# Pair products with 104 stationary columns instead of 108, in a one-core recommendation tower

## The chip, the cores and the metric

One core of a Trainium2 chip. The metric is the device time of one execution in microseconds: 396.53 us is the median of three runs before the change (395.9 to 397.41).

## What is computed

```python
e = stack([tbl_f[ids[:, f]] for f in range(26)], axis=1)          # 2048 x 26 x 128
combined = concatenate([dense[:, None, :], e], axis=1)            # 27 features
interactions = einsum('bfd,bgd->bfg', combined, combined)
pairs = interactions[:, iu, ju]                                   # triu, k=1: 351 pairs
h = concatenate([dense, pairs, dense], axis=1)                    # 607
h = maximum(h @ W_top1 + b_top1, 0)                               # 512
h = maximum(h @ W_top2 + b_top2, 0)                               # 256
y = h @ W_top3
```

## The kernel before

The batch goes in 8 slabs of two tiles of 128 rows. GpSimd gathers rows of 17 tables (272 indirect DMAs in all) which TensorE transposes; nine tables of 1,000 rows are looked up by one-hot products on TensorE. For each four batch rows, one product has all 27 features of the four (108 columns) stationary and the last 26 (104 columns) moving; its fp32 product appears as two records in the trace. ScalarE copies the products into `stage`, SyncE stores the ones that belong to one batch row to DRAM as `pair_products`, and loads the 351 pairs back with a strided access as three chunks of 117 partitions, pairs on partitions. VectorE splits each chunk into a high and a low part for the first layer. The layers of a slab run during the next slab, but for the last slab, whose store, load and layers stand at the end with nothing to overlap them.

Of the kernel before, what the change touches and what calls it, by code (L numbers as in the profile page):

```python
# [24 lines left out]
FEATURES = SPARSE + 1  # L25
# [17 lines left out]
SLAB = TILE * SLAB_TILES  # L43
SLABS = BATCH // SLAB
GROUP = 4
RIGHT = FEATURES - 1
BLOCK = GROUP * FEATURES
BLOCK_COLS = GROUP * RIGHT
QUARTER = TILE // GROUP
GROUPS = SLAB_TILES * QUARTER  # L50

# [1 line left out]


REACH = FEATURES // 2
PAIR_ROWS = [(RIGHT + 1) * f + k - 1 for f in range(FEATURES - 1) for k in range(1, REACH + 1)]
PAIR_ROWS += list(range(REACH, RIGHT))
PAIR_CHUNK = 9 * REACH
PAIR_CHUNKS = PAIRS // PAIR_CHUNK

# [98 lines left out]
def build(nc, dense_by_slab, ids, ids16, tables, w_inter, w_dense, w2, unit_columns, out):  # L159
    f32, f32r, i32 = mybir.dt.float32, mybir.dt.float32r, mybir.dt.int32  # L160
# [4 lines left out]
    with ExitStack() as ctx:  # L165
# [34 lines left out]
        inter = sb("inter", [PAIR_CHUNK, PAIR_CHUNKS, SLAB], f32)  # L200
# [10 lines left out]
        columns = sb("columns", [128, H1C + 2 * H2C], f32)  # L211
        b1s, b2s, w3s = columns[:, 0:H1C], columns[:, H1C:H1C + H2C], columns[:, H1C + H2C:]
        ident = sb("ident", [128, 128], f32)
        scratch = nc.dram_tensor("pair_products", (FEATURES * RIGHT, SLAB), f32, kind="Internal").ap()

        lookup = [ctx.enter_context(nc.psum_tensor(f"lookup{i}", [128, 512], f32)) for i in range(LOOKUP_BANKS)]
        gram = [ctx.enter_context(nc.psum_tensor(f"gram{i}", [128, 512], f32)) for i in range(GRAM_BANKS)]
# [35 lines left out]
        inter_loaded = [sem(f"inter_loaded{c}") for c in range(PAIR_CHUNKS)]  # L253
# [36 lines left out]
        @block.sync  # L290
        def _(sp):
            def load_dense(slab):
                if not is_first(slab):

                    sp.wait_ge(dense_copied, total(slab, 1))
                    sp.wait_ge(dense_placed, total(slab, 1))
                sp.dma_start(dense_t[:, :], dense_by_slab[slab[1]]).then_inc(dense_loaded, 16)

            def load_hot_ids(slab, part):

                lo, hi = part_tables(part)
                if not is_first(slab):

                    sp.wait_ge(hot_rows_made, total(later(slab, -1), len(ID_PARTS), part + 1))
                sp.dma_start(hot_ids[:, lo:hi, :], ids16[slab[1], lo:hi, :].partition_broadcast(128)
                             ).then_inc(hot_ids_loaded[part], 16)

            def store_products(tiles):

                first, n = tiles[0], len(tiles)  # L310
                for j in range(GROUP):
                    dst = scratch[:, j * GROUPS + first * QUARTER:j * GROUPS + (first + n) * QUARTER]
                    src = stage_v[j:BLOCK:GROUP, j:BLOCK_COLS:GROUP, first:first + n, :]
                    sp.dma_start(dst.rearrange("(f g) q -> f g q", f=FEATURES),  # L314
                                 src.rearrange("f g h q -> f g (h q)")).then_inc(products_stored, 16)

            def bounce(slab):

                if is_last(slab):

                    sp.wait_ge(gram_emptied, total(slab, GRAM_FILLS, GRAM_TILE_FILLS))
                    store_products([0])
                    sp.wait_ge(gram_emptied, total(slab, GRAM_FILLS, GRAM_FILLS))
                    store_products([1])
                else:
                    sp.wait_ge(gram_emptied, total(slab, GRAM_FILLS, GRAM_FILLS))
                    store_products([0, 1])

                stored = 2 * STORES if is_last(slab) else STORES
                sp.wait_ge(products_stored, total(slab, 16 * STORES, 16 * stored))  # L330

                per = PAIR_CHUNK // REACH
                for c in range(PAIR_CHUNKS):
                    n = min(per, FEATURES - 1 - c * per)
                    src = bass.AP(scratch.tensor, (RIGHT + 1) * c * per * SLAB,
                                  [[(RIGHT + 1) * SLAB, n], [SLAB, REACH], [1, SLAB]])
                    sp.dma_start(inter[0:n * REACH, c, :], src).then_inc(inter_loaded[c], 16)
                sp.dma_start(inter[PAIR_CHUNK - REACH:PAIR_CHUNK, PAIR_CHUNKS - 1, :],
                             scratch[REACH:RIGHT, :]).then_inc(inter_loaded[PAIR_CHUNKS - 1], 16)

            def slab_steps(slab):
                if not is_last(slab):
                    if not is_last(later(slab, 1)):

                        for part in range(len(ID_PARTS)):
                            load_hot_ids(later(slab, 2), part)
                    load_dense(later(slab, 1))
                bounce(slab)

            sp.dma_start(idx[:, 0, :], ids[0:TILE, :]).then_inc(idx_loaded, 16)  # L350
            load_hot_ids(FIRST, 0)
            load_table(sp, 0)
            load_hot_ids(FIRST, 1)
            load_table(sp, 2)
            load_hot_ids(FIRST, 2)
            sp.dma_start(idx[:, 1:, :], ids[TILE:, :].rearrange("(n p) f -> p n f", p=TILE)).then_inc(later_idx_loaded, 16)
            load_table(sp, 4)
            load_dense(FIRST)
            load_table(sp, 6)
            load_table(sp, 8)  # L360
            sp.dma_start(w1p.rearrange("p (c n) -> p c n", c=PAIR_CHUNKS),
                         w_inter.rearrange("(c p) n -> p c n", p=PAIR_CHUNK)).then_inc(w1p_loaded, 16)
            sp.dma_start(w2r.rearrange("p (c n) -> p c n", c=H1C),
                         w2.rearrange("(c p) n -> p c n", p=128)).then_inc(w2_loaded, 16)
            sp.dma_start(w1d, w_dense[0:EMBED, :]).then_inc(w1d_loaded, 16)
            sp.dma_start(w1d_again, w_dense[EMBED:2 * EMBED, :]).then_inc(w1d_loaded, 16)
            sp.dma_start(columns[:, :], unit_columns).then_inc(columns_loaded, 16)
            for part in range(len(ID_PARTS)):
                load_hot_ids(later(FIRST, 1), part)
            for n in range(SLABS):  # L370
                slab_steps((0, n))

            sp.wait_ge(mlp_emptied, SLABS * MLP_FILLS)
            sp.dma_start(out, y[:, :]).then_inc(y_stored, 16)
            sp.wait_ge(y_stored, 16)
# [30 lines left out]
        def _(act):  # L406
# [43 lines left out]
            def gram_evacuate(slab, h):  # L450
                for b in range(GRAM_TILE_FILLS):
                    fill = h * GRAM_TILE_FILLS + b
                    act.wait_ge(gram_filled, total(slab, GRAM_FILLS, fill + 1))
                    src = gram[fill % GRAM_BANKS][0:BLOCK, 0:4 * BLOCK_COLS].rearrange("p (q c) -> p c q", q=4)
                    nc.scalar.copy(stage_v[0:BLOCK, :, h, 4 * b:4 * b + 4], src).then_inc(gram_emptied, 1)  # L455

# [64 lines left out]
        def _(dve):  # L521
# [58 lines left out]
            def split_inter(slab):  # L580


                for c in range(PAIR_CHUNKS):

                    loads = 2 if c == PAIR_CHUNKS - 1 else 1
                    dve.wait_ge(inter_loaded[c], total(later(slab, 1), 16 * loads))
                    nc.vector.tensor_copy(inter_high[:, c, :], inter[:, c, :]).then_inc(inter_high_split, 1)
                    dve.wait_ge(inter_high_split, total(slab, PAIR_CHUNKS, c + 1))
                    nc.vector.tensor_tensor(inter_low[:, c, :], inter[:, c, :], inter_high[:, c, :],
                                            ALU.subtract).then_inc(inter_split, 1)  # L590
# [58 lines left out]
        def _(pe):  # L649
# [40 lines left out]
            def self_products(slab, h):  # L690

                pe.wait_ge(dense_placed, total(slab, 1, 1))
                for filled, vector in ((vector_emptied, True), (scalar_emptied, False)):
                    pe.wait_ge(filled, total(slab, emptied(LOOKUP_FILLS - 1, vector),
                                             emptied(tile_fill(1, 0) - 1 if h == 0 else LOOKUP_FILLS - 1, vector)))
                for b in range(GRAM_TILE_FILLS):
                    fill = h * GRAM_TILE_FILLS + b
                    back, prev = previous_user(fill, GRAM_FILLS, GRAM_BANKS)
                    if not (back and is_first(slab)):

                        pe.wait_ge(gram_emptied, total(later(slab, -back), GRAM_FILLS, prev + 1))
                    for i in range(4):
                        q = 4 * b + i
                        four = emb[:, h, q, :, :]
                        last = nc.tensor.matmul(gram[fill % GRAM_BANKS][0:BLOCK, i * BLOCK_COLS:(i + 1) * BLOCK_COLS],  # L705
                                                four.rearrange("p f j -> p (f j)"),
                                                four[:, 1:FEATURES, :].rearrange("p f j -> p (f j)"),
                                                start=True, stop=True)
                    last.then_inc(gram_filled, 1)
# [168 lines left out]
```

## Time and profile before

| what | us |
| --- | --- |
| median of three runs | 396.53 |
| the profiled execution, its time | 395.19 |
| its span | 393.2 |
| TensorE busy | 356.1 |
| GpSimd busy | 273.5 |
| GpSimd waiting for TensorE ahead of gathers, in total | 0.6 |
| 64 records of products, a tile of a middle slab | 6.08 |
| TensorE's wait for gathered rows ahead of the last tile's transposes | 4.41 |
| the four issues of the last store, together | 3.47 |
| TensorE reaches the third chunk of pairs in the last slab, at | 383.9 |

Busy times are sums over the span. The last three quarters of the span run in a cycle of one slab; the stretch behind the last gather, from 361 us on, is a chain of its own.

### The profile page before, as it was taken

To read this page: it belongs to the slowest core of one execution; us is meant where nothing else is said; L and a number is where in the kernel's file an instruction comes from. 1 tells how busy PE (TensorE), PEld (TensorE's weight loads), DVE (VectorE), ACT (ScalarE), POOL (GpSimd) and SP (SyncE) were. 2 spreads that over 40 slices of the span, in tenths; PEclk is the share of its full clock that TensorE was granted. 3 is DMA by queue.
4 is the path that set the end of the run, shared out by engine and by line. 5 is a ranking of instruction groups with operands and counts; after the bars stand their busy time and mean duration, and the time that the engine had idled before them with its cause. 6 is when DMAs were issued, how large, how long until landed. Compare 5 with 4: busy or idle time off the path is not lost.

```text
span 393.2 us, 8750 instructions
## 1 busy us (share of the span) xinstructions
PE 356.1 (91%) x3088; PEld 350.4 (89%) x3088; DVE 193.0 (49%) x518; ACT 162.2 (41%) x300; POOL 273.5 (70%) x279
## 2 busy tenths in 40 slices
PE   0564889999999999999999999999999999994997
PEld 0563879999999999999999989999999989994986
DVE  0497524774347542764167433774067533751053
ACT  2352574245523744345523633354523533242412
POOL 4777777777777777777777777777777777774000
PEclk9988798999999999999999999999999999998799
DMA  8999341543253423532253424431252124324030
GB/s 187 247 251 279 73 107 46 126 114 87 64 127 97 100 65 85 140 93 53 65 127 97 95 67 99 125 99 48 67 132 77 47 67 109 103 53 78 0 75 1
DMA packets 46977, 39.04 MB, mean 99 GB/s; under 512 B 33462, under 2 KB 39854, under 8 KB 46962
## 3 DMA queue, kind: packets, MB, share of 16 engines
q1 hardware_dynamic: 37642, 18.95, 19.8%
q0 software_dynamic: 8704, 17.84, 17.5%
q10 hardware_dynamic: 616, 2.05, 1.9%
q8 instruction: 9, 0.15, 0.2%
q14 instruction: 6, 0.05, 0.0%
HBM read 33.06 MB, written 5.76 MB: 99 GB/s over the span
## 4 chain that ended last, share of the span: by engine, by line
PE 59%; POOL 19%; issue 7%; SPq 7%; DMA 6%; ACT 1%; POOLq 0%; DVE 0%
PE lookup L670 24%; POOL rows L391 19%; PE gram L705 18%; PE lookup L686 5%; SPq L288 5%; DMA hot_ids<-ids 3%; PE mlp L729 3%; PE mlp L730 3%; PE mlp L731 3%; PE mlp L800 1%; DMA pair_products<-stage 1%; DMA inter<-pair_products 1%; DMA rows<-tbl,idx 1%; SPq L314 1%; ACT emb L279 0%
## 5 line engine op out<-in xcount | busy, mean ns | idle before, releaser
L391 POOL DMA_INDIRECT rows<-tbl,idx x272 | 272.7, 1003 | 85.9 <-issue 82.0
L670 PE MATMUL lookup<-hot,table_high 125*128 125x256 f32 x576 | 146.0, 293 | 17.5 <-DVE table_low L551 13.3
L546 DVE TENSOR_SCALAR hot<-hot_rows 128x512 fp32r<-128x512 f16 (+1 forms) x320 | 109.3, 409 | 104.4 <-PE lookup L670 95.3
L670 PE MATMUL lookup<-hot,table_low 125*128 125x256 f32 x576 | 142.7, 287 | 0.0
L670 PEld LDWEIGHTS lookup<-hot,table_high 125*128 125x128 f32 x576 | 112.8, 196 | 19.0 <-issue 13.3
L670 PEld LDWEIGHTS lookup<-hot,table_low 125*128 125x128 f32 x576 | 112.9, 196 | 0.0
L705 PE MATMUL gram<-emb 128*108 128x104 f32 x1024 | 103.9, 264 | 1.5 <-DVE emb L279 0.9
L705 PEld LDWEIGHTS gram<-emb 128*108 128x108 f32 x1024 | 102.8, 181 | 2.1 <-issue 2.1
L455 ACT COPY stage<-gram 108x416 f32<-108x416 f32 x128 | 64.7, 505 | 39.1 <-PE gram L705 39.1
L276 ACT COPY emb<-lookup 128x512 f32<-128x512 f32 (+1 forms) x40 | 21.8, 544 | 102.7 <-PE lookup L670 102.7
L686 PE MATMUL lookup<-ident,rows 128*128 128x128 f32 x272 | 39.2, 279 | 14.5 <-ACT emb L279 8.9
L686 PEld LDWEIGHTS lookup<-ident,rows 128*128 128x128 f32 x272 | 31.4, 142 | 17.1 <-issue 11.3
L575 DVE CAST h_high<-hidden 128x256 fp32r<-128x256 f32 x32 | 10.0, 312 | 56.8 <-ACT hidden L415 56.8
L279 DVE COPY emb<-lookup 128x512 f32<-128x512 f32 (+1 forms) x48 | 25.7, 546 | 17.4 <-PE lookup L686 17.4
L439 ACT ACTIVATE hot_rows<-hot_ids,minus_first_row 128x512 f16<-128x512 int16 (+2 forms) x24 | 22.5, 937 | 9.3 <-DMA hot_ids<-ids 9.3
L279 ACT COPY emb<-lookup 128x512 f32<-128x512 f32 x32 | 18.7, 587 | 12.6 <-PE lookup L686 12.6
L729 PE MATMUL mlp<-inter_high,w1p_high 117*128 117x256 f32 x84 | 23.7, 282 | 0.0
L731 PE MATMUL mlp<-inter_high,w1p_low 117*128 117x256 f32 x84 | 23.7, 282 | 0.0
L730 PE MATMUL mlp<-inter_low,w1p_high 117*128 117x256 f32 x84 | 23.6, 281 | 0.0
L415 ACT ACTIVATE hidden<-mlp,columns 128x256 f32<-128x256 f32 x28 | 13.3, 474 | 22.1 <-PE mlp L731 22.1
L729 PE MATMUL mlp<-h_high,w_high 128*128 128x256 f32 x56 | 16.3, 291 | 0.0
L729 PEld LDWEIGHTS mlp<-inter_high,w1p_high 117*128 117x128 f32 x84 | 15.9, 190 | 0.0
(73 smaller groups left out, 267.1 us busy)
## 6 DMA issues: line engine op xcount, KB each, us to landing
pair_products<-stage SPq DMA_DIRECT2D x28, 175.5 KB
rows<-tbl,idx POOLq DMA_INDIRECT x272, 2.6
raw<-tbl SPq DMA_DIRECT2D x5, 448.0 KB
hot_ids<-ids SPq DMA_DIRECT2D x8, 256.0 KB, 3.3
inter<-pair_products SPq DMA_DIRECT2D x16, 117.0 KB
raw<-tbl ACTq DMA_DIRECT2D x4, 448.0 KB
hot_ids<-ids SPq DMA_DIRECT2D x8, 192.0 KB
hot_ids<-ids SPq DMA_DIRECT2D x8, 128.0 KB, 3.4
```

The lines of the kernel that those rows point to most:

```text
L276: return copy(emb[:, :, :, f:f + n, :].rearrange("p h q f j -> p f (h q) j"), bank[:, 0:n * SLAB].rearrange("p (f q j) -> p f q j", f=n, j ...
L279: return copy(emb[:, h, :, 1 + b * PER_BANK:1 + b * PER_BANK + n, :].rearrange("p q f j -> p f q j"), bank[:, 0:n * TILE].rearrange("p (f ...
L391: nc.gpsimd.indirect_dma_start(rows[h][:, n * EMBED:(n + 1) * EMBED], None, tables[f], bass.IndirectOffsetOnAxis(idx[:, tile, f:f + 1], ax ...
L439: nc.scalar.activation(hot_rows[:, lo:hi, :], hot_ids[:, lo:hi, :], ACT.Identity, bias=minus_first_row[:, 0:1]).then_inc(hot_rows_made, 1)
L455: nc.scalar.copy(stage_v[0:BLOCK, :, h, 4 * b:4 * b + 4], src).then_inc(gram_emptied, 1)
L546: nc.vector.tensor_scalar(hot[:, k, 0:n, :], hot_rows[:, first:first + n, :], float(k), None, ALU.is_equal).then_inc(hot_made, 1)
L670: last = nc.tensor.matmul(lookup[fill % LOOKUP_BANKS][:, n * SLAB:(n + 1) * SLAB], part[t][:, k * EMBED:(k + 1) * EMBED], hot[0:ROW_PARTS, ...
L686: last = nc.tensor.transpose(lookup[fill % LOOKUP_BANKS][:, i * TILE:(i + 1) * TILE], rows[h][:, f * EMBED:(f + 1) * EMBED], ident[:, :])
L705: last = nc.tensor.matmul(gram[fill % GRAM_BANKS][0:BLOCK, i * BLOCK_COLS:(i + 1) * BLOCK_COLS], four.rearrange("p f j -> p (f j)"), four[ ...
L729: nc.tensor.matmul(dst, w_high, x_high, start=start, stop=False)
L730: nc.tensor.matmul(dst, w_high, x_low, start=False, stop=False)
L731: return nc.tensor.matmul(dst, w_low, x_high, start=False, stop=stop)
```

## The change

The products keep features 0 to 25 stationary, 104 columns, and features 1 to 26 moving. DRAM then holds 26 rows of 26 products for each batch row, 676 for 702. The pairs that the dropped feature had as a row, itself with features 1 to 13, are read from its column instead: twelve rows at a stride of 26 and one more row, so the last chunk comes by four loads for two, and the order of the weights of layer 1 follows.

```diff
-BLOCK = GROUP * FEATURES
-BLOCK_COLS = GROUP * RIGHT
+BLOCK = BLOCK_COLS = GROUP * RIGHT
...
-PAIR_ROWS = [(RIGHT + 1) * f + k - 1 for f in range(FEATURES - 1) for k in range(1, REACH + 1)]
+BAND_ROWS = RIGHT - 1
+PAIR_ROWS = [(RIGHT + 1) * f + k - 1 for f in range(BAND_ROWS) for k in range(1, REACH + 1)]
+PAIR_ROWS += [RIGHT * g + RIGHT - 1 for g in range(1, REACH)] + [RIGHT * RIGHT - 1]
 PAIR_ROWS += list(range(REACH, RIGHT))
+LAST_CHUNK_LOADS = 4
...
-        scratch = nc.dram_tensor("pair_products", (FEATURES * RIGHT, SLAB), f32, kind="Internal").ap()
+        scratch = nc.dram_tensor("pair_products", (RIGHT * RIGHT, SLAB), f32, kind="Internal").ap()
...
-                    sp.dma_start(dst.rearrange("(f g) q -> f g q", f=FEATURES),
+                    sp.dma_start(dst.rearrange("(f g) q -> f g q", f=RIGHT),
                                  src.rearrange("f g h q -> f g (h q)")).then_inc(products_stored, 16)
...
-                    n = min(per, FEATURES - 1 - c * per)
+                    n = min(per, BAND_ROWS - c * per)
...
-                sp.dma_start(inter[PAIR_CHUNK - REACH:PAIR_CHUNK, PAIR_CHUNKS - 1, :],
-                             scratch[REACH:RIGHT, :]).then_inc(inter_loaded[PAIR_CHUNKS - 1], 16)
+                with_last = bass.AP(scratch.tensor, (2 * RIGHT - 1) * SLAB, [[RIGHT * SLAB, REACH - 1], [1, SLAB]])
+                for first, n, src in ((PAIR_CHUNK - 2 * REACH, REACH - 1, with_last),
+                                      (PAIR_CHUNK - REACH - 1, 1, scratch[RIGHT * RIGHT - 1:RIGHT * RIGHT, :]),
+                                      (PAIR_CHUNK - REACH, REACH, scratch[REACH:RIGHT, :])):
+                    sp.dma_start(inter[first:first + n, PAIR_CHUNKS - 1, :], src).then_inc(
+                        inter_loaded[PAIR_CHUNKS - 1], 16)
...
-                    loads = 2 if c == PAIR_CHUNKS - 1 else 1
+                    loads = LAST_CHUNK_LOADS if c == PAIR_CHUNKS - 1 else 1
...
-                                                four.rearrange("p f j -> p (f j)"),
+                                                four[:, 0:RIGHT, :].rearrange("p f j -> p (f j)"),
```

## Rows read from the trace of the kernel before

**Rows 1.** Groups: line, engine, form, count | busy us, mean ns | idle before:

```profile
L391 POOL DMA_INDIRECT rows<-tbl,idx x272 | 272.7, 1003 | 85.9 <-issue 82.0
L705 PE MATMUL gram<-emb 128*108 128x104 f32 x1024 | 103.9, 264 | 1.5 <-DVE emb L279 0.9
```

**Rows 2.** Chain that ended last, from 355 us: start, us, what:

```profile
358.00 2.92 DMA rows<-tbl,idx
...
362.94 8.63 PE gram L705 x64
...
374.66 3.55 DMA pair_products<-stage
```

**Rows 3.** Timelines of SyncE's queue and VectorE, last slab: start, us, what:

```profile
380.51 0.48 SPq L338 DMA_DIRECT2D inter<-pair_products  x1
...
382.96 0.29 DVE L587 CAST inter_high<-inter 117x256 fp32r<-117x256 f32 x1
383.29 0.42 DVE L589 TENSOR_TENSOR inter_low<-inter,inter_high 117x256 fp32r<-117x256 f32 x1
```

## The prediction

> From the first gather on, GpSimd sets the time of the gathers: 272 of them at 1.003 us and 0.30 us of issue each, and of its 85.9 us of idle time 82.0 are issue [rows 1]. The table puts only 0.6 us of it down to TensorE. So the end of the last gather, 360.9 us [rows 2], barely depends on how fast the products are.
>
> The change takes 4 of 108 columns off the stationary side of 1,024 product records, which follow each other at 95 ns (6.08 us for 64). If the stationary columns set that pace, 3.5 ns go from each, 3.6 us of TensorE work in all; if the 104 moving columns do, nothing goes. Of the seven slabs ahead of the last this mostly turns into longer waiting for gathers, at most 0.6 us of it moving the gathers forward; I count 0.3.
>
> Only the last slab's end pays in full. Its 64 records take 8.63 us [rows 2]; 4/108 of that is 0.3 us. Storing 676 rows for 702 takes 3.7% of the four issues (3.47 us in the table) and of the transfer's 3.55 us [rows 2], at most 0.2 us. Against that, SyncE issues two more loads for the last chunk of pairs, at 0.48 us each as the short one now [rows 3], 0.9 us less 0.1 for the shorter band load. VectorE finishes that chunk at 383.71 [rows 3], and TensorE wants it at 383.9, so 0.2 us is slack and some 0.6 us is lost. Sum: -0.3 - 0.3 - 0.2 + 0.6 = -0.2 us, 396.3 us.
>
> The strongest way to a slower end is TensorE idling longer before the last tile's products: these already ran at 135 ns for 95 after a 4.4 us wait, and if the lower clock reaches the whole tile (64 x 190 ns = 12.2 us) and the loads cost 1 us, the time is 401 us. The other way, a store that spreads better from 26 partitions would save 1 to 2 us.
>
> I predict 396.3 us, 8 times in 10 between 394.7 and 398.0; faster by over 0.5% 0.12, within 0.5% 0.78, slower 0.10.

## The result and the profile after

| | before | after |
| --- | --- | --- |
| median of 22 runs, us | 396.89 | 395.77 |
| lowest and highest, us | 394.88 to 399.53 | 392.75 to 397.12 |
| the profiled execution, us | 395.19 | 396.39 |
| its span, us | 393.2 | 394.5 |

The ratio is 0.9964, 95% interval 0.9946 to 0.9981: about 1.4 us faster, with everything from 0.8 to 2.1 us inside the interval. Single executions of one kernel spread over 4 us, and the profiled one of after happens to be longer than that of before. The two spans therefore say nothing; stages are compared below.

The groups of the page after, as in [rows 1]:

```profile
L397 POOL DMA_INDIRECT rows<-tbl,idx x272 | 273.3, 1005 | 85.9 <-issue 82.3
L711 PE MATMUL gram<-emb 128*104 128x104 f32 x1024 | 99.1, 259 | 1.4 <-DVE emb L281 0.9
```

64 records of products in a middle slab, in the timeline of TensorE: first before, then after.

```profile
304.95 6.24 PE L705 MATMUL gram<-emb 128*108 128x104 f32 x64
```

```profile
305.75 6.03 PE L711 MATMUL gram<-emb 128*104 128x104 f32 x64
```

A run of 64 is 0.21 us shorter, 3.3 ns a record, 0.42 us a slab, 3.4 us for the kernel. In this trace 2.6 us of it show up as longer waiting for gathered rows: TensorE's waits after, in total, times and longest; before, it was 5.6 us in 3 waits.

```profile
PE lookup L692 <- DMA rows<-tbl,idx: 8.2, 11, 4.4
```

GpSimd never had that slack to take. All gathers between 96 and 361 us, the group of GpSimd, before and then after; the last column is its idle time:

```profile
L391 POOL DMA_INDIRECT rows<-tbl,idx x205 | 203.0, 990 | 62.5 <-issue 62.2 <-PE lookup L686 0.3
```

```profile
L397 POOL DMA_INDIRECT rows<-tbl,idx x206 | 202.7, 984 | 62.8 <-issue 62.8
```

Its idle time is issue, but for 0.3 us before, so the gathers follow each other without a pause. What did change is the length of one: 984 ns for 990, which over 204 gathers is 1.2 us.

The chain behind the last gather, after, as in [rows 2]:

```profile
359.83 2.52 DMA rows<-tbl,idx
...
363.29 8.54 PE gram L711 x64
...
374.97 4.40 DMA pair_products<-stage
```

And the timelines of SyncE's queue and VectorE at the end of the last slab, after, as in [rows 3]:

```profile
372.39 3.39 SPq L316 DMA_DIRECT2D pair_products<-stage  x4
379.38 2.31 SPq L339 DMA_DIRECT2D inter<-pair_products  x3
381.74 1.10 SPq L344 DMA_DIRECT2D inter<-pair_products  x3
...
384.32 0.29 DVE L593 CAST inter_high<-inter 117x256 fp32r<-117x256 f32 x1
384.65 0.43 DVE L595 TENSOR_TENSOR inter_low<-inter,inter_high 117x256 fp32r<-117x256 f32 x1
```

From the first issue of the last store to the first load it is 372.39 to 379.38, 6.99 us; before it was 372.12 to 378.22, 6.10 us. In the middle slabs the same stretch went the other way, from a mean of 8.09 to 6.51 us over six slabs. There nothing on the chain waits for it.

Why a gather is sometimes longer can be read in the kernel before. The timelines of GpSimd and VectorE around 242 us:

```profile
238.69 0.95 POOL L391 DMA_INDIRECT rows<-tbl,idx  x1 [0.30 <-issue]
239.94 0.94 POOL L391 DMA_INDIRECT rows<-tbl,idx  x1 [0.30 <-issue]
...
242.44 0.95 POOL L391 DMA_INDIRECT rows<-tbl,idx  x1 [0.30 <-issue]
243.69 1.08 POOL L391 DMA_INDIRECT rows<-tbl,idx  x1 [0.30 <-issue]
245.07 1.10 POOL L391 DMA_INDIRECT rows<-tbl,idx  x1 [0.30 <-issue]
246.47 0.95 POOL L391 DMA_INDIRECT rows<-tbl,idx  x1 [0.30 <-issue]
247.73 1.09 POOL L391 DMA_INDIRECT rows<-tbl,idx  x1 [0.30 <-issue]
249.12 1.09 POOL L391 DMA_INDIRECT rows<-tbl,idx  x1 [0.30 <-issue]
...
242.70 2.99 DVE L546 TENSOR_SCALAR hot<-hot_rows 128x512 fp32r<-128x512 f16 x8 [11.18 <-PE lookup L670]
246.54 2.85 DVE L546 TENSOR_SCALAR hot<-hot_rows 128x512 fp32r<-128x512 f16 x8 [0.85 <-PE lookup L670]
```

While VectorE is idle (231.5 to 242.7) a gather takes 0.94 to 0.95 us. Those that start inside a burst of eight one-hot writes take 1.08 to 1.10; the two that start just ahead of a burst, at 242.44 and 246.47, still 0.95. Counted over the trace from 75 us on, with "beside" for a start during an instruction of VectorE or less than 0.1 us ahead of it: of 66 gathers that start beside a one-hot write, 57 are over 1.00 us (mean 1,068 ns); of 33 that start beside one of VectorE's splits (the casts and subtractions between SBUF tiles), 18 are; of 16 that start beside a copy out of PSUM, none; of the 105 others, one (mean 945). After, the one-hot writes still catch 52 of 59, the splits only 11 of 37. So the theory to test was: TensorE's saving itself is hidden behind the gathers, and what is gained comes from fewer gathers meeting VectorE, because TensorE's new timing moves VectorE's bursts. The rival was the shorter store.

### The profile page after: what moved, and what is told of

Its sections match the earlier page's. It is cut to its first block, busy times and chain, and to the rows that moved or that the text cites. A ratio compares the mean times of both kernels' runs of the same rounds, so it can differ in the third digit from the quotient of the medians.

```text
span 394.5 us, 8766 instructions
## 1 busy us (share of the span) xinstructions
PE 353.1 (90%) x3088; PEld 345.3 (88%) x3088; DVE 193.4 (49%) x518; ACT 162.5 (41%) x300; POOL 274.1 (69%) x279
## 4 chain that ended last, share of the span: by engine, by line
POOL 60%; issue 20%; SPq 7%; PE 6%; DMA 6%; ACT 1%; POOLq 0%; DVE 0%
POOL rows L397 60%; SPq L290 5%; DMA hot_ids<-ids 3%; PE gram L711 2%; PE lookup L676 1%; DMA pair_products<-stage 1%; DMA inter<-pair_products 1%; DMA rows<-tbl,idx 1%; SPq L316 1%; PE lookup L692 0%; PE lookup L735 0%; POOLq L167 0%; SPq L307 0%; PE gram L737 0%; PE gram L736 0%
## 5 line engine op out<-in xcount | busy, mean ns | idle before, releaser
L711 PE MATMUL gram<-emb 128*104 128x104 f32 x1024 | 99.1, 259 | 1.4 <-DVE emb L281 0.9
L711 PEld LDWEIGHTS gram<-emb 128*104 128x104 f32 x1024 | 97.9, 175 | 2.0 <-issue 2.0
L461 ACT COPY stage<-gram 104x416 f32<-104x416 f32 x128 | 64.8, 506 | 34.4 <-PE gram L711 34.4
L692 PE MATMUL lookup<-ident,rows 128*128 128x128 f32 x272 | 40.4, 279 | 17.0 <-ACT emb L281 8.7
L557 DVE TENSOR_TENSOR table_low<-raw,table_high 125x1024 fp32r<-125x1024 f32 x9 | 10.7, 1220 | 11.1 <-ACT table_high L465 11.1
```

The costliest lines, as they stand in the source:

```text
L692: last = nc.tensor.transpose(lookup[fill % LOOKUP_BANKS][:, i * TILE:(i + 1) * TILE], rows[h][:, f * EMBED:(f + 1) * EMBED], ident[:, :])
```

## Experiments

**The columns back alone.** The kernel after, with the 27th feature stationary again; the smaller store and the four loads stay.

```diff
-    gram[...][0:BLOCK, ...], four[:, 0:RIGHT, :].rearrange("p f j -> p (f j)"),
+    gram[...][0:GROUP * FEATURES, ...], four.rearrange("p f j -> p (f j)"),
```

> The kernel after, with the 27th feature back in the stationary operand alone (108 columns by 104); store of 26 rows and the four loads stay. Pace theory (fewer stationary columns let TensorE fall into step with the gathers earlier, and in that step fewer gathers meet VectorE's work): the gain goes, ratio to before 0.999 to 1.002, and a gather from 96 us on averages about 990 ns as before (984 after). Store theory (shorter stores disturb the gathers less): the gain stays, ratio about 0.996, gathers about 984 ns. Both: 64 records at 6.08 us again, the store of a middle slab at about 6.5 us until the loads, as after.

Measured: ratio to before 1.0005 (0.9973 to 1.0036), 396.67 us against 397.21. The group of the gathers, 96 to 361 us:

```profile
L397 POOL DMA_INDIRECT rows<-tbl,idx x205 | 203.1, 991 | 62.5 <-issue 61.9 <-PE lookup L692 0.6
```

64 records take 6.24 us again, and gathers are as long as before although the middle stores stay short (6.45 us). The store theory falls as far as the gathers go; the gain goes with the columns, though the interval still touches that of the change. The last slab's store took 372.30 to 379.22, 6.92 us, so its extra 0.8 us belongs to the 26 rows and not to the columns.

**The loads alone.** The kernel before with the four loads of the last chunk and the new order of the weights.

```diff
-    n = min(per, FEATURES - 1 - c * per)
+    n = min(per, BAND_ROWS - c * per)
...
-    one load of the last REACH rows
+    with_last (12 rows at a stride of 26), one row, REACH rows
```

> The kernel before with the four loads of the last chunk and their order of weights alone; 108 columns and 27 stored rows stay. Pace and store theories both: no gain, ratio 1.000 to 1.0015, all of it behind the last gather: two more issues of 0.24 and 0.30 us, of which some 0.2 us were slack; gathers at about 990 ns. Were the loads part of the gain, the ratio would be below 0.998.

Measured: ratio 1.0011 (0.9982 to 1.0040). SyncE's queue in the last slab:

```profile
373.59 3.46 SPq L317 DMA_DIRECT2D pair_products<-stage  x4
379.67 2.31 SPq L340 DMA_DIRECT2D inter<-pair_products  x3
382.02 1.10 SPq L345 DMA_DIRECT2D inter<-pair_products  x3
```

The store with 27 rows takes 6.08 us again. The three short loads take 1.10 us together for the 0.48 of one. From the first load to the end of the span it is 15.4 us, against 15.0 before; in the kernel after it was 15.1, and 15.3 in a second trace of it; with the columns put back 15.1. The loads cost 0.1 to 0.5 us.

**Less TensorE work by other means.** The kernel before, with four of the 144 one-hot products of a slab left out: the low part of the first table in four of its eight chunks.

```diff
-    for part in (table_high, table_low):
+    for part in (table_high, table_low) if t or k not in (1, 2, 3, 4) else (table_high,):
```

> The kernel before with 4 of the 144 one-hot products of a slab left out (the low part of the first table's rows in four of its eight chunks), so TensorE has 4 x 0.12 = 0.48 us less work a slab, about what the change takes (0.42 us), with columns, store and loads as before. Pace theory: much the same gain as the change, ratio about 0.996, gathers from 96 us on at about 984 ns. Store theory: ratio 0.999 to 1.001, gathers at 990 ns.

Measured: ratio 0.9992 (0.9957 to 1.0026). The group of the gathers, 96 to 361 us, and TensorE's wait for gathered rows:

```profile
L391 POOL DMA_INDIRECT rows<-tbl,idx x205 | 202.0, 985 | 62.5 <-issue 62.5
```

```profile
PE lookup L686 <- DMA rows<-tbl,idx: 8.2, 8, 4.7
```

In the trace the copy of the change's saving did what the change did: TensorE waits 8.2 us for rows and gathers average 985 ns. The time doesn't follow beyond noise, so this run supports the mechanism and not a size.

**Twice as much.** The same with two tables, eight products, 0.96 us a slab (`t not in (0, 2)` for `t`).

> The kernel before with 8 of the 144 one-hot products of a slab left out (the low part of two tables' rows in four of eight chunks), 0.96 us of TensorE work a slab, twice what was left out with four. If the time went with the amount of TensorE's work, gathers would save twice as much: some 2.6 us over the last six slabs, about 978 ns each, ratio about 0.993. If GpSimd sets the pace and TensorE's work only shifts which gathers VectorE meets: no such doubling, gathers within 980 to 990 ns, the other 0.5 us a slab turning into longer waits of TensorE for gathered rows, ratio 0.995 to 1.0.

Measured: ratio 1.0043 (1.0022 to 1.0065), 397.78 us against 396.08. With less to do the kernel is slower, which neither expectation had. The group of the gathers, 96 to 361 us, and in GpSimd's timeline the first gathers of the fourth and the eighth slab:

```profile
L391 POOL DMA_INDIRECT rows<-tbl,idx x204 | 203.2, 996 | 62.2 <-issue 61.0 <-PE lookup L686 1.2
```

```profile
140.61 0.94 POOL L391 DMA_INDIRECT rows<-tbl,idx  x1 [0.30 <-issue]
...
317.81 1.09 POOL L391 DMA_INDIRECT rows<-tbl,idx  x1 [0.30 <-issue]
```

Four slabs take 177.2 us, 44.3 each. In the trace before, which this run starts from, the same two gathers start at 140.42 and 316.71, 44.1 a slab; after, at 142.00 and 317.42, 43.9. Here 13 gathers are over 1.00 us in each of slabs four to seven, and in the last three of these at the same places; before it is 10 to 14, after 9 to 11. So gathers are 6 ns longer than before, 1.2 us over 204 of them, and TensorE holds gathers up for 1.2 us where it was 0.3: together 2.1 us, for the 1.7 us between the medians. TensorE and GpSimd seem to have fallen into a step in which more gathers meet VectorE's bursts. So the amount of TensorE's work doesn't set the time; as far as one trace shows, its timing does, and in either direction.

**VectorE's one-hot writes cut down.** The kernel before; from the third table on VectorE writes 16 of 256 columns of the one-hot operand, and TensorE multiplies what stands there.

```diff
-    nc.vector.tensor_scalar(hot[:, k, 0:n, :], hot_rows[:, first:first + n, :], ...
+    cols = SLAB if u == 0 else 16
+    nc.vector.tensor_scalar(hot[:, k, 0:n, 0:cols], hot_rows[:, first:first + n, 0:cols], ...
```

> The kernel before with VectorE writing only 16 of 256 columns of the one-hot operand for all tables but the first two (the others keep what stood there), TensorE's work as before. If VectorE's one-hot writes lengthen the gathers that run beside them (a gather beside none takes 944 ns, beside one 1,038 ns on average): one-hot writes from 109 us to about 55 us, gathers from 96 us on from 990 ns to about 970 ns, time about 4 us less, ratio about 0.990. If TensorE's pace or DMA traffic made the long gathers: still about 990 ns, and ratio 0.999 to 1.001.

Measured: 387.92 us, ratio 0.9786 (0.9729 to 0.9843). The page's groups of the two engines, and then the group of the gathers from 96 to 361 us:

```profile
L391 POOL DMA_INDIRECT rows<-tbl,idx x272 | 265.9, 978 | 86.3 <-issue 82.3
L547 DVE TENSOR_SCALAR hot<-hot_rows 128x32 fp32r<-128x32 f16 (+2 forms) x320 | 71.8, 254 | 125.9 <-PE lookup L671 107.3
```

```profile
L391 POOL DMA_INDIRECT rows<-tbl,idx x204 | 196.0, 961 | 62.2 <-issue 61.9 <-PE lookup L687 0.3
```

VectorE's one-hot writes fall from 109.3 to 71.8 us, the gathers from 272.7 to 265.9 us, and the median is some 9 us lower (7.1 us between the two traces) with TensorE's work untouched. Only 10 of the 50 gathers that start beside a one-hot write are now over 1.00 us. The writes fell less than expected (71.8 us for about 55) and the time more (9 us for 4), but the side the run takes is clear: gathers set the time, and VectorE sets their length. From the third slab's first gather to the end of the last one TensorE now idles for 1.4 us, before for 5.6, so gathers still shorter could give little more.

**The change once more.** The kernel after, unchanged.

> The kernel after once more, unchanged, for a second trace. If its shorter gathers belong to the change and not to one execution: again about 984 ns for a gather from 96 us on, against 990, 991 and 992 in the three traces with 108 columns, the last slab's store again at about 7.0 us until the loads against 6.1, and a ratio of about 0.996. If the first trace was a chance: 990 ns, and the store at 6.1 us.

Measured: ratio 0.9972 (0.9956 to 0.9989), 394.89 us against 396.08. The group of the gathers, 96 to 361 us, and SyncE's queue in the last slab:

```profile
L397 POOL DMA_INDIRECT rows<-tbl,idx x204 | 201.8, 989 | 62.2 <-issue 62.2
```

```profile
370.61 3.39 SPq L316 DMA_DIRECT2D pair_products<-stage  x4
377.60 2.31 SPq L339 DMA_DIRECT2D inter<-pair_products  x3
```

The gain is there again, and the last store takes 6.99 us again. The gathers don't repeat: 989 ns, near the 990, 991 and 992 of the three traces with 108 columns. One trace seems to show one of several steps that GpSimd and VectorE fall into, so the 984 of the first was partly chance. TensorE's wait for gathered rows doesn't repeat either, 6.2 us in 7 waits for 8.2 in 11. Its idle time of every cause does, from the third slab's first gather to the end of the last one: 7.9 us here and 8.6 in the first trace of the change, 5.1 to 6.0 in the three traces with 108 columns. Gathers over 1.00 us, from 75 us on: 63 in the first trace of the change and 74 in this one, 76, 86 and 78 in the three with 108 columns, 66 with 0.48 us of other work left out and 82 with 0.96.

## Why the prediction held, and which of its steps failed

The time after, 395.77 us (ratio 0.9964, interval 0.9946 to 0.9981), lies in the range that was given, 394.7 to 398.0 us, and the change is under half a per cent, as forecast; the gain of 0.2 us that was named came out as 1.1 to 1.4. Two of the steps held, three did not, and that the time fell so near the forecast is in part luck: gathers that got shorter, for which the sum had no term, and a last store 0.9 us longer where up to 0.2 us was to be saved, cancel in part.

The main cause: the change takes 3.4 us of work from TensorE, but GpSimd's gathers set the time. Between 96 and 361 us all of GpSimd's 62.8 us of idle time is issue; it waited for nobody, so a faster TensorE only idles longer, 8.6 and 7.9 us in the two traces of the change, from the third slab's first gather to the end of the last one, in place of 5.1 to 6.0 in three with 108 columns. Leaving 0.48 us of other TensorE work out of each slab gave a ratio of 0.9992 (0.9957 to 1.0026), and leaving 0.96 us out gave 1.0043 (1.0022 to 1.0065): more of the same saving bought nothing. What is gained lies, as far as the traces tell, in how long the gathers are, and an instruction of VectorE that runs when a gather starts makes it longer.

- **Held: the product's own saving.** 3.5 ns for each of 1,024 records was predicted if the stationary columns set the pace; 64 records went from 6.24 to 6.03 us, 3.3 ns each. The Trainium skill, page "TensorE: Matmul & The Clock Gate", section "LDWEIGHTS (loading the stationary operand)", gives a weight load's time as about its columns over 1.2 in ns, by an estimate 3.3 ns for four columns; the trace agrees with its 3.3 ns.
- **Held: the saving turns into idle time of TensorE** and moves no gather by itself, since the gathers run without a pause.
- **Failed: gathers of a fixed length, moved forward by at most 0.6 us.** In the trace before, a gather that starts while VectorE is idle takes 945 ns on average, one that starts beside a one-hot write 1,068. In that trace 60 gathers start 0.05 us or more into a one-hot write that still runs 0.13 us later. Each is longer by 0.02 to 0.24 us, and that is, to within 0.02 us, what this one write still had to run 0.13 us into the gather. So a gather is held until the one write ends, and not until the burst of eight does. With VectorE's one-hot writes cut from 109.3 to 71.8 us and nothing else lightened, the kernel took 387.92 us, ratio 0.9786. VectorE's writes wait for TensorE (95.3 of the 104.4 us that VectorE idles before them in the trace before), so when TensorE's timing moves, the bursts move against the gathers: 984 and 989 ns a gather in two traces of the change, 985 with 0.48 us of other work left out, 996 with 0.96 us, and 990, 991 and 992 in the three traces with 108 columns. The sum had no term for that. The Trainium skill, page "SBUF — State Buffer", section "Who interferes with whom", says that VectorE, in the two-port modes that copies, casts and operations with a scalar can enter, and GpSimd exclude each other for a whole instruction. The trace agrees for the one-hot writes (57 of the 66 gathers that start beside one are over 1.00 us, and the 60 above are held to the end of theirs) and, with less, for casts: in the second trace of the change 12 gathers that start in a cast are 0.01 to 0.09 us longer. Copies out of PSUM lengthen none of 16.
- **Failed: a shorter store, worth up to 0.2 us at the end.** (3.7% of the issues' 3.47 us and of the transfer's 3.55 comes to 0.26.) Storing 26 rows for 27 makes the middle slabs' store shorter, 8.09 to 6.51 us until the loads. The rival of a store that spreads better, worth 1 to 2 us, so came there, where nothing waits for it. In the last slab, on the chain, the store is longer: 6.99, 6.99 and 6.92 us in three traces with 26 rows, 6.08 to 6.13 in five with 27. The packets of the traces show where that comes from. With 26 rows all but 52 of the last store's 2,704 are written some 5.0 us after its first issue, ahead of the 5.3 to 5.5 us that it takes with 27. Those 52, a thirteenth of one of its four DMAs, start only at 5.5 to 5.6 us, within 0.02 us of the end of a transfer of 16,384 bytes of instructions that began at 4.6; so it is in all three traces. With 27 rows such a transfer ran beside the last store in three of the five traces, and no such gap is there. So the term that the sum lacked seems to be a load of instructions in the way of one DMA engine's share of the store. That both are on one engine is argued from this order and was not tested: the trace doesn't name the engines, and no run moved the transfer. The Trainium skill, page "DMA: Bandwidth & Descriptors", section "Why a DMA increments its semaphore by 16 and not by 1", says that a transfer uses the largest number of engines up to 16 that divides the slowest dimension of both its sides, which by an estimate is 9 for 27 rows and 13 for 26. The trace agrees: beside the last store run 36 packets of 4 bytes with 27 rows and 52 with 26, nine and thirteen for each of its four DMAs.
- **Mis-sized: the two more loads, 0.6 us.** They were priced at 0.48 us each like the short one there was; all three short loads together issue in 1.10 us, and with the loads put alone into the kernel before it took 397.24 against 397.21 us (ratio 1.0011, 0.9982 to 1.0040). From the first load to the end they cost 0.1 to 0.5 us in four traces.

The rival of a last tile wholly at the lower clock, which gave 401 us, didn't come: its 64 records took 8.54 us and, in the second trace, 7.81, against 8.63 before and 7.85 to 8.98 in the five other traces with 108 columns. That tile runs partly at the lower of the clock's two levels, 1.2 and 2.4 GHz, behind a wait of 4.4 us before and in the first trace after (granted 0.71 on average between 362 and 372 us before, 0.68 after), and the spread buries the 0.2 us that the columns save there.

What carries the 0.3% that is left is settled in kind only. With the 108 columns put back alone into the new kernel the ratio was 1.0005 (0.9973 to 1.0036), with the new loads alone 1.0011, so the gain goes with the columns as far as these intervals tell. Of its paths to the end the traces show one, shorter gathers, worth 1.2 us over 204 of them in one trace of the change (984 for 990 ns) and 0.2 us in the other (989), of which the last store takes 0.9 us back. From the third slab's first gather to the end of the last one it took 263.9, 264.3 and 264.0 us in the three traces with 108 columns and 262.6 and 263.6 in the two of the change; the stretch behind took 33.0 to 33.7 us with either. So what the traces gain, they gain among the gathers. Ahead of that stretch the two traces of the change differ by 2.1 us (98.2 and 96.1), more than the whole gain, and so single traces don't add up to the 1.1 to 1.4 us of the medians and ratios. How often an execution falls into the better step was not measured.

## What to carry to other kernels

An engine that is 91% busy isn't the pacer when its neighbour runs without a gap: look for the engine whose idle time is all issue, and ask what lengthens its instructions. Where software gathers are that engine, VectorE's bursts beside them are worth more than any saving on TensorE: 38 us less one-hot writing gave 9 us here, 3.4 us less of TensorE work about 1.4. When two engines fall into step, a small saving elsewhere can shift the step and cost as well as gain, so one trace and one saving of the kind don't give a slope. And a stretch that gets longer although it moves fewer bytes is worth reading packet by packet, for what else was on its way.

## What the runs showed of the hardware that was not expected

Less TensorE work made the kernel slower: with 0.96 us a slab less the ratio was 1.0043, 44.3 us a slab for 44.1 before. A gather that starts 0.05 us or more into a one-hot write of VectorE grew by just what that write still had to run 0.13 us later, 0.02 to 0.24 us, in 60 of 60 cases in the trace before. A store of 26 partitions in place of 27 moved 4% fewer packets and took 1.6 us less in runs of 256 B in the middle slabs, but 0.9 us more in runs of 128 B in the last one, in every trace: there 52 of its packets started only when a 16 KB transfer of instructions had ended, 0.5 us or more behind the rest.
